# The low part of the features made by VectorE and copied by ScalarE, with GpSimd's work in a new order

### What is the reference?

```python
deg = jnp.maximum((adj != 0).astype(jnp.float32).sum(-1), 1.0)
x = x + relu((adj_norm @ layernorm(x) + layernorm(x)) @ W + b)      # adj is 4096 x 4096
xf = layernorm(x)                                                   # 4096 x 256
logits = xf @ Wr + br
topk_w, topk_idx = jax.lax.top_k(softmax(logits), 2)
...
for e in range(16):
    h = gelu(xf @ W1[e] + b1[e], approximate=False)
    y = y + combine[:, e:e + 1] * (h @ W2[e] + b2[e])
out = x + (xf + y)
```

### What does the change do?

The low part is now made by VectorE, once instead of twice, in its step between the normalisation and the second transpose; ScalarE copies it to its second place. GpSimd makes two of the four adjacency requests, then the power, then the other two requests, then the scatters.

```diff
@@ -672,6 +672,11 @@
             act.activation(parts[k % 2][:, 0, :, :], xf_twice[k % 2], ACT.Copy)\
                .then_inc(ev("high_made"), 1)
 
+        def low_twin(r, odd):
+
+            after(act, "low_made", r)
+            act.activation(parts[odd][:, 1, 1, :], parts[odd][:, 1, 0, :], ACT.Copy).then_inc(ev("low_twin"), 1)
+
         def place_numbers(i, k):
             r = tile(i, k)
             after(act, "place_sum", r)
@@ -744,6 +749,7 @@
             if has_s:
                 make_base(i, k - 1)
             if has_r:
+                low_twin(r, k % 2)
                 place_numbers(i, k - 2)
             if has_s:
                 copy_xf_T(s)
@@ -973,6 +979,11 @@
              .then_inc(ev("weight0_put"), 1)
             V.tensor_scalar(rowinfo[:, odd, 1, 1:2], ex2[:, :], sc[:, 1:2], 1.0 / (SH * SW), ALU.mult, ALU.mult)\
              .then_inc(ev("weight_put"), 1)
+
+        def low_part(r, odd):
+            after(V, "high_made", r)
+            V.tensor_tensor(parts[odd][:, 1, 0, :], xf[:, odd, :], parts[odd][:, 0, 0, :], ALU.subtract)\
+             .then_inc(ev("low_made"), 1)
 
         V.wait_ge(ev("constants"), CONSTANTS)
         V.wait_ge(ev("consts_in"), 16 * len(consts))
@@ -1025,6 +1036,8 @@
             turn(0)
             if has_s:
                 norm_x1(s, 1 - odd)
+            if has_r:
+                low_part(r, odd)
             turn(1)
             if has_r:
                 put_places(i, k - 2)
@@ -1240,21 +1253,16 @@
         L.affine_select(out=tri, in_=tri, compare_op=ALU.is_ge, fill=0.0, base=0,
                         pattern=[[1, E], [-1, E]], channel_multiplier=0).then_inc(ev("tri_made"), 1)
 
-        def more_adj(i, k):
+        def more_adj(i, k, quarters):
             t = tile(i, k)
             if is_(t, lambda t: t >= AB):
                 L.wait_ge(ev("at_made"), t * CH - (AB - 1) * CH)
-            for b in range(Q):
+            for b in quarters:
                 load_adj(L, i, k, b)
 
         def rstd1(s):
             after(L, "x1_var", s)
             L.tensor_tensor(vr[:, 1:2], vr[:, 0:1], mhalf[:, 0:1], ALU.pow).then_inc(ev("x1_rstd"), 1)
-
-        def low_part(s, odd):
-            after(L, "high_made", s)
-            L.tensor_tensor(parts[odd][:, 1, :, :], xf_twice[odd], parts[odd][:, 0, :, :], ALU.subtract)\
-             .then_inc(ev("low_made"), 1)
 
         def list_tokens(s, odd):
             after(L, "placed", s)
@@ -1262,7 +1270,7 @@
             after(L, "weight0_put", s)
             after(L, "weight_put", s)
             after(L, "high_made", s)
-            after(L, "low_made", s)
+            after(L, "low_twin", s)
             passed(L)
             for k in range(TOPK):
                 at_place = bass.IndirectOffsetOnAxis(ap=posi[:, odd, k:k + 1].bitcast(U32), axis=0)
@@ -1272,11 +1280,12 @@
             t, odd = tile(i, k), k % 2
             s, r = t - 1, t - 2
             if is_(t, lambda t: t + AB - 1 < T):
-                more_adj(i, k + AB - 1)
+                more_adj(i, k + AB - 1, (0, 1))
             if is_(s, lambda s: 0 <= s < T):
                 rstd1(s)
+            if is_(t, lambda t: t + AB - 1 < T):
+                more_adj(i, k + AB - 1, (2, 3))
             if is_(r, lambda r: 0 <= r < T):
-                low_part(r, odd)
                 list_tokens(r, odd)
 
         over_tiles(L, step)
```

### What did one profiled run look like?

How to read it: one execution, slowest core, us unless ns; L and a number is a source line. 1 busy time by engine, 2 the same in 40 slices (tenths; PEclk the granted TensorE clock), 3 DMA queues, 4 the chain that set the end, 5 groups by cost and what they waited for, 6 DMA issues and landing times. The chain is left out here.

```text
span 666.1 us, 17021 instructions
## 1 busy us (share of the span) xinstructions
PE 598.5 (90%) x4796; PEld 462.3 (69%) x4797; DVE 456.1 (68%) x1369; ACT 231.9 (35%) x483; POOL 335.6 (50%) x375
## 2 busy tenths in 40 slices
PE   2999999999999999999943999899999999999993
PEld 1687888888888788888831666566666777676772
DVE  2665888888888788888873666577665565565562
ACT  2785333332333222333330444343433323332331
POOL 6232466667666667766451123455444444434443
PEclk9999999999999999999975999999999999999998
DMA  8908699999999989999287344566654443343420
GB/s 228 236 13 160 132 195 196 196 193 190 190 196 180 196 171 190 193 198 200 87 316 242 99 113 110 127 141 138 136 84 75 80 80 67 67 75 64 74 49 1
DMA packets 67450, 94.60 MB, mean 142 GB/s; under 512 B 9232, under 2 KB 42288, under 8 KB 66896
## 3 DMA queue, kind: packets, MB, share of 16 engines
q0 software_dynamic: 32928, 51.03, 45.4%
q1 hardware_dynamic: 32176, 40.32, 19.7%
q10 hardware_dynamic: 2304, 2.72, 1.2%
HBM read 103.71 MB, written 25.83 MB: 194 GB/s over the span
## 5 line engine op out<-in xcount | busy, mean ns | idle before, releaser
L484 PE MATMUL bank<-wall,at_xg 128*128 128x257 f16 x1024 | 238.6, 274 | 5.9 <-DVE at_xg L832 5.8
L486 PE MATMUL bank<-wall,at_xg 128*128 128x256 f16 x1024 | 233.1, 273 | 0.0
L1299 POOL DMA_INDIRECT out_dram<-orows,at_xg x79 | 128.1, 1622 | 179.2 <-DMA out_dram<-orows,at_xg 98.0
L590 PE MATMUL bank<-wall,feat 128*128 (+1 forms) x474 | 117.2, 384 | 10.9 <-issue 7.9
L484 PEld LDWEIGHTS bank<-wall,at_xg 128*128 128x128 f16 x1024 | 102.8, 100 | 28.0 <-DVE at_xg L832 13.9
L769 ACT ACTIVATE hgs<-hgs 128x512 f32<-128x512 f32 x79 | 49.8, 630 | 198.2 <-DVE hgs L1123 195.9
L1129 DVE SCALAR_TENSOR_TENSOR hl<-bank,xseT 128x512 f16<-128x512 f32 x79 | 54.6, 692 | 92.1 <-ACT xseT L775 68.5
L1269 POOL DMA_INDIRECT rows<-feat,posi x64 | 66.7, 1042 | 91.1 <-issue 91.1
L486 PEld LDWEIGHTS bank<-wall,at_xg 128*128 128x128 f16 x1024 | 100.3, 98 | 15.0
L613 PE MATMUL bank<-wall,xseT 128*128 (+1 forms) x632 | 108.1, 273 | 0.0
L590 PEld LDWEIGHTS bank<-wall,feat 128*128 128x128 f16 x474 | 45.9, 98 | 59.1 <-issue 23.8
(11 more groups left out here) (146 smaller groups left out, 802.2 us busy)
## 6 DMA issues: line engine op xcount, KB each, us to landing
abuf<-in_adj_dram POOLq DMA_DIRECT2D x128, 256.0 KB
wst<-in_L_ffn_W_dram SPq DMA_DIRECT2D x32, 512.0 KB
at_xg<-rows SPq DMA_DIRECT2D x79, 136.0 KB
out_dram<-orows SPq DMA_DIRECT2D x32, 128.0 KB
abuf<-in_L_ffn_b_dram SPq DMA_DIRECT2D x4, 1024.0 KB
wall<-in_x_dram SPq DMA_DIRECT2D x12, 256.0 KB, 13.9
rows<-pad ACTq DMA_DIRECT2D x12, 136.0 KB, 2.7
out_dram<-orows,at_xg POOLq DMA_INDIRECT x79
```

What stands on the lines that cost most here:

```text
L484: both = [lambda: pe.matmul(ps_acc[odd][:, 0:D + 1], w, yh[:, j, 0:D + 1], start=j == 0, stop=j == T - 1), lambda: pe.matmul(ps_acc[odd][: ...
L486: lambda: pe.matmul(ps_acc[odd][:, 0:D], w, yl[:, j, :], start=False, stop=False)]
L590: mm = pe.matmul(q_h[r % 2][:, :], a, w, start=n == 0, stop=n == 3 * DC - 1)
L1299: L.indirect_dma_start(out, bass.IndirectOffsetOnAxis(ap=info[r][:, 0:1].bitcast(U32), axis=0), orow[r], None, bounds_check=N - 1, oob_is_ ...
```

### What were the times without the change?

| | before |
|---|---|
| time, median of three | 667.8 us (667.58 to 668.6) |
| the profiled execution's time | 667.72 us |
| its span in the trace | 666.1 us |
| TensorE busy | 598.5 us (90%) |
| VectorE busy | 456.1 us (68%) |
| GpSimd busy | 335.6 us (50%) |
| ScalarE busy | 231.9 us (35%) |

### Did it help?

New time over old: 0.9747, so faster.

The changed kernel takes 651.98 us (median of six, 650.71 to 654.42) where the kernel before took 668.69 us beside it (median of six, 667.58 to 670.76). The ratio is 0.9747, with a 95% interval of 0.9722 to 0.9773: 2.5% faster, some 17 us. The profiled execution has a span of 650.2 us, where the one before had 666.1.

A forecast was written before the change was run, and what follows sets the result against it. TensorE was taken to set the graph stage's pace, pausing for VectorE. From 667.8 us, 7.5 us of its waiting and 1.5 us of tail came off, giving 658.8 us, 80% between 654.5 and 664.5.

The forecast's parts named there:

- The step that failed: Graph stage, TensorE's weight loads: of 13.9 us waiting for transposes about 7.5 us comes back, as pauses partly hide behind matmuls.
- the steps on VectorE: Graph stage, per tile: VectorE's schedule gains about 1.1 + 0.6 - 0.4 = 1.3 us ahead of its second transpose, 40 us over 31 tiles.
- the wait on the power: VectorE waits 1.1 us a tile for GpSimd's power; two requests moved behind it let it start 1.18 us earlier.
- the disturbed normalisation: VectorE's normalisation takes 1.04 us against 0.42 for a comparable pass, disturbed by GpSimd's low part; most of 0.6 us returns.
- a cost of 0.4: VectorE pays for one new pass, the low part taken from GpSimd, about 0.42 us a tile.
- The wait that was named: VectorE stands still 29.9 us over 27 tiles for GpSimd's power, which comes behind four requests of 0.59 us each.
- The tail: After the last tile, where GpSimd's low part overlaps a short VectorE operation on the chain: about 1.5 us gained.
- The rival: DMA 93% busy, half of each request awaits variance: late adjacency data, 0.1 us a tile lost, about 671 us; slower 0.06.

### Why was the prediction wrong?

The direction was right, and the size was off by nearly half: 9 us were forecast, with a range of 654.5 to 664.5 us, and some 17 us came.

**The main cause.** Before the change the 32 tiles ran at the pace of a ring that went from GpSimd's power -1/2 through VectorE's normalisation, transpose, places and weights, and GpSimd's scatters and four requests back to the power: 8.88 us a tile. TensorE's own work for a tile takes about 8.34 us. The change takes some 1.2 us of requests and some 0.6 us of held normalisation out of the ring and adds a 0.4 us pass, which leaves about 7.5 us as an estimate, below TensorE's floor. The stage runs at 8.34 us a tile, and 0.54 us times 31 tiles is the measured 16.7 us. Without three of TensorE's products a tile the kernel before hardly changed (8.88 to 8.83 us a tile), while the changed kernel went from 8.34 to 8.13: TensorE's work bounds the second and not the first.

**The step that failed: how much of TensorE's waiting comes back.** The prediction had TensorE set the pace, with pauses, and took 7.5 us of the 13.9 us that weight loads waited for transposes, on the ground that pauses partly hide behind matmuls in the pipeline. That sum was mis-sized twice. It left out a second wait of the same engine, 10.0 us of loads that waited for the normalised features, which the same list of waits held, so that 23.9 us were to be had. And the discount was wrong: the two waits fell by 20.0 us, to 3.9, and the stage by 16.7, so 84% of the waiting came back where 54% had been assumed (a third, smaller wait of the weight loads, for the routing mask, grew from 2.9 to 4.6 us). The overlap that hides a pause is largely one of the modelled records: a matmul has 0.27 us there and the next starts 0.11 us later, and at the matmuls the same two waits show only 10.0 us. Taking three products a tile out of the kernel before, 10 us of work, turned 9.7 us of it into those two waits (23.9 to 33.6 us) and moved the time by only 0.3% (to 666.41 us), which shows that these waits were real idle time and that TensorE did not set the pace.

**What the steps on VectorE were worth.** The prediction's gain of 1.1 us a tile for the wait on the power, 0.6 for the disturbed normalisation and a cost of 0.4 were about right as sizes, but they are not added up by TensorE's time. With only the order of GpSimd's requests changed the kernel took 654.81 us, with only the low part moved 661.67, with both 651.98. The first alone brings the ring near TensorE's floor; the second alone leaves it at 8.62 us a tile; beyond the floor nothing counts (the power moved ahead of all four requests as well: 652.29 us).

**The disturbed normalisation was read rightly.** The prediction took 0.6 us of it for a disturbance by GpSimd's low part. In the tile at 200 us it took 1.06 us and ended 0.16 us behind that low part (201.81 and 201.65 us). With nothing but a wait that keeps the two apart, all 32 took 402 to 407 ns and the whole kernel 653.40 us. The Trainium skill, SBUF — State Buffer, section "Who interferes with whom", has a rule for this: VectorE and GpSimd share a pair of ports as an exclusive lock, an operation such as this scalar one with a single tensor input can need the pair, depending on its operands, and the loser is blocked fully, not slowed. The trace agrees with a full block, as a pass of 0.40 us by itself lasted until just behind the other's end. No run here shows which ports it used.

**The wait that was named was not the measure.** VectorE's 29.9 us behind the power was put first in the argument. With the one wait added it stayed at 29.5 us and the kernel was 2.3% faster; with three of the four requests again ahead of the power in the changed kernel it came back to 7.8 us without a change of the tile period. In a ring each member stands idle while the others work, so its idle time does not say what a shorter ring would give.

**The tail gave nothing.** The prediction had 1.5 us after the last tile, where the low part holds a short VectorE operation. VectorE did become faster there: from the last normalisation to the counts it took 7.5 us before and 5.2 after. But from the last normalisation to the first block it took 18.3 us before and 18.7 after. The DMA engines are nearly fully busy there with 4 MB of expert biases, two weights and the pads, and the pads landed in 4.76 us instead of 2.93. With 2 MB of the biases moved behind the first blocks, they landed in 2.55 us, the first block came 2.8 us earlier, and the kernel took 649.27 us against 652.27 beside it. So the transfers, not VectorE's chain, set at least that part of the tail.

**The rival did not come.** It was feared that half of each request, now behind the variance, would make data late. The DMA engines did go from 0.93 to 1.02 busy and from 182 to 207 GB/s, but no transpose was seen waiting for data, and with three products a tile taken from TensorE the period still fell to 8.13 us, at up to 212 GB/s. A share of one by these records was thus not yet a limit.

### What carries over to other kernels?

Where several in-order engines hand work to one another in each turn of a loop, follow one turn from an instruction back to the same instruction of the next turn: if nothing on the way waits for the busiest engine, that ring is the pace, and shortening any link of it pays until the ring meets the busiest engine's own time. So estimate the two periods, and take their difference; do not add gains part by part. Count a TensorE's pauses at its weight loads, over all the releasers that the change touches, and look for pairs of VectorE and GpSimd operations that overlap before moving work: here one wait that kept them apart was worth as much as moving the work.

### What did the runs show of the hardware?

A VectorE operation can be held over two instructions of GpSimd. With only the order of GpSimd's requests changed, three of the 32 normalisations took about 2.2 us, from the time of GpSimd's requests to just behind its low part that followed them, while most others that met requests alone took 0.45 us. One such stretch, VectorE's and GpSimd's timelines of that kernel:

```profile
233.90 2.18 DVE L919 TENSOR_SCALAR xf<-orows,mv,vr 128x256 f32<-128x256 f32 x1
```

```profile
233.61 1.13 POOL L252 DMA_DIRECT2D abuf<-in_adj_dram  x2
234.75 1.17 POOL L1256 TENSOR_TENSOR feat<-xf,feat 128x512 f16<-128x512 f32 x1
```

It began 0.85 us before the low part did by the records, and ended 0.16 us behind it. The kernel before shows the same once in its tail: a 0.17 us one-hot comparison that lasted from 346.57 to 348.35 us, over the end of a scatter and the low part that followed it (347.13 to 348.29 us). Why the hold begins ahead of the recorded start of GpSimd's instruction was not settled.

GpSimd began to scatter 1.04 us after VectorE had written the last weight that the scatter needs (203.29 to 204.33 us), with nothing on the trace that it waited for in between. In the changed kernel (202.14 to 203.19 us) and in the kernel with one wait added (203.58 to 204.61 us) it is the same. On a ring, such a start counts like work.
